# Graph network kernel: node stages with a ring of fetched rows, batch norm sums by chunk, layer norm by blocks

## The edit

Fetches in `pna_nodes` and `add_sums` read their indices straight from `end_i` and `out_end_i` into a ring of four chunks, and the loops over chunks are written out. In `pna_nodes` the rows are used in place: one multiplication by 1/degree for sum and square sum, the sign of the minimum moved into the weights, the mask moved into the last addition of `Y`. Batch norm's sums and sums of squares (of values shifted by the mean of the first chunk) are taken chunk by chunk in the loop. Scaling, residual, layer norm and store then go in seven blocks of 14 node tiles, with the scaling of six of them on GpSimd. `add_sums` takes layer norm and store of each chunk in its loop. In `gine_nodes` the bias b2 is a 65th row of W2, met by a row of ones in `hid`.

```diff
-        def pna_nodes():
+        def pna_nodes(table):
+            RING = 4
...
                     def _(pool):
-                        fetch(pool, r1, win, R, win_ready, fetched)
+                        for c in range(NCH):
+                            wait(pool, t_done, (c - RING + 1) * CH)
+                            for k in range(CH):
+                                m = c * CH + k
+                                pool.indirect_dma_start(R[:, c % RING, k, :], None, r1,
+                                                        bass.IndirectOffsetOnAxis(end_i[:, m:m + 1], 0)
+                                                        ).then_inc(fetched[c % RING], 16)
                         pool.tensor_tensor(X[:, :, :], X[:, :, :], H[:, :, :], ALU.add).then_inc(residual, 1)
+                        pool.wait_ge(bn, BN_STEPS)
+                        for k in range(1, WIDES):
+                            pool.tensor_tensor(Y[:, wide(k), :], Y[:, wide(k), :], wide_nodes(fac2), ALU.mult
+                                               ).then_inc(scaled, 1)
+                            pool.wait_ge(scaled, 2 * k - 1)
+                            pool.tensor_tensor(Y[:, wide(k), :], Y[:, wide(k), :], wide_nodes(off), ALU.add
+                                               ).then_inc(scaled, 1)
...
+                        def means(c):
+                            q = c % RING
+                            dve.wait_ge(fetched[q], (c // RING + 1) * (CH * 16))
+                            dve.tensor_tensor(R[:, q, :, 0:P], R[:, q, :, 0:P],
+                                              col["rdeg"][:, nodes(c)].unsqueeze(2).broadcast_to([P, CH, P]), ALU.mult
+                                              ).then_inc(mean_done, 1)
...
+                        for m in range(CH, NT + 2):
+                            linear(m, CH, NT)
+                            c = m // CH
+                            if m % CH == 2 and c <= NCH - 1:
+                                add_up(c - 1)
+                            elif m % CH == 3 and c + 1 < NCH:
+                                means(c + 1)
+                            elif m % CH == 4 and c + 1 < NCH:
+                                variance(c + 1)
+                            elif m % CH == 6 and c <= NCH - 1:
+                                add_up_squares(c - 1)
...
-                        step(dve.tensor_reduce(acc[:, :], Y[:, :, :].rearrange("p a f -> p f a"), AX.X, ALU.add))
-                        dve.wait_ge(bn_pe, 1)
-                        step(dve.tensor_scalar(mu[:, :], bank[4][:, 0:F], 1.0 / NODES, None, ALU.mult))
-                        step(dve.tensor_tensor(Y[:, :, :], Y[:, :, :], all_nodes(mu), ALU.subtract))
...
-                        step(dve.tensor_reduce(acc[:, :], SQ.rearrange("p a f -> p f a"), AX.X, ALU.add))
...
-                        step(dve.tensor_tensor(Y[:, :, :], Y[:, :, :], all_nodes(fac2), ALU.mult))
-                        step(dve.tensor_tensor(Y[:, :, :], Y[:, :, :], all_nodes(beta), ALU.add))
+                        step(dve.tensor_reduce(acc[:, :, :], S[:, :, :, :].rearrange("p s a f -> p s f a"), AX.X,
+                                               ALU.add))
...
+                        def front(k):
+                            wait(dve, scaled, 2 * k)
+                            dve.scalar_tensor_tensor(X[:, wide(k), :], Y[:, wide(k), :], 0.0, X[:, wide(k), :], ALU.max,
+                                                     ALU.add).then_inc(x_new, 1)
+                            dve.wait_ge(x_new, k + 1)
+                            step(dve.tensor_reduce(col["t0"][:, wide(k)], X[:, wide(k), :], AX.X, ALU.add))
+                            step(dve.tensor_scalar(col["mean"][:, wide(k)], col["t0"][:, wide(k)], 1.0 / F, None, ALU.mult))
+                            dve.tensor_tensor(H[:, wide(k), :], X[:, wide(k), :], per_node("mean", k), ALU.subtract
+                                              ).then_inc(centered, 1)
...
-                        step(dve.scalar_tensor_tensor(X[:, :, :], Y[:, :, :], 0.0, X[:, :, :], ALU.max, ALU.add))
+                        front(0)
+                        for k in range(1, WIDES):
+                            spread(k - 1)
+                            front(k)
+                            scale(k - 1)
+                        spread(WIDES - 1)
+                        scale(WIDES - 1)
...
                     def _(act):
...
+                        squares(0)
+                        roots(0)
+                        for m in range(NT):
+                            evacuate(m)
+                            c = m // CH
+                            if m % CH == 3 and c:
+                                y_squares(c - 1)
+                            if m % CH == 4 and c + 1 < NCH:
+                                squares(c + 1)
+                                roots(c + 1)
...
         def add_sums(table):
...
+                            dve.tensor_reduce(col["t0"][:, nodes(c)], X[:, nodes(c), :], AX.X, ALU.add
+                                              ).then_inc(summed, 1)
...
+                            dve.scalar_tensor_tensor(H[:, nodes(c), :], H[:, nodes(c), :], 0.0, per_node("rstd", c),
+                                                     ALU.max, ALU.mult).then_inc(normed, 1)
...
         def gine_nodes():
...
-                hid = tmp("hid", [F, 2, 4 * P])
+                hid = tmp("hid", [F + 1, 2, 4 * P])
...
-                        dve.tensor_tensor(X[:, :, :], X[:, :, :], b2[:, :].unsqueeze(1).broadcast_to([P, NT, F]),
-                                          ALU.add).then_inc(b2_done, 1)
+                        dve.memset(hid[F:F + 1, :, :], 1.0).then_inc(unit_row, 1)
...
-        pna_nodes()
-        norm(2, htab[1])
+        pna_nodes(htab[1])
         sum_edges()
-        add_sums()
-        norm(3, htab[2])
+        add_sums(htab[2])
```

More of the change, by code:

```diff
@@ L60 @@
 BIG = 1e30
+BN_STEPS = 13
 def wait(eng, s, value):
@@ L1389, in pna_nodes, with wide_nodes, per_node @@
                 accs = tmp("accs", [P, 3, F])
-                acc = tmp("acc", [P, F])
+                S = tmp("S", [P, 2, CH, F])
+                acc = tmp("acc", [P, 2, F])
                 mu = tmp("mu", [P, F])
+                mu_sq = tmp("mu_sq", [P, F])
+                var = tmp("var", [P, F])
                 fac = tmp("fac", [P, F])
                 fac2 = tmp("fac2", [P, F])
[L1395 to L1409, removed]
+                off = tmp("off", [P, F])
+                def wide_nodes(t):
+                    return t[:, :].unsqueeze(1).broadcast_to([P, WIDE, F])
+                def per_node(name, k):
+                    return col[name][:, wide(k)].unsqueeze(2).broadcast_to([P, WIDE, F])
                 with nc.Block() as block:
@@ L1442, in variance @@
[L1442 to L1489, removed]
                         n = [0]
@@ new lines, in variance, with linear @@
+                        def variance(c):
+                            dev = R[:, c % RING, :, F:2 * F]
+                            dve.wait_ge(mean_done, c + 1)
+                            dve.wait_ge(ms_done, c + 1)
+                            dve.tensor_tensor(dev, dev, ms[:, c % 2, :, :], ALU.subtract).then_inc(var_done, 1)
+                            dve.wait_ge(var_done, c * 2 + 1)
+                            dve.tensor_scalar(dev, dev, 0.0, None, ALU.max).then_inc(var_done, 1)
+                        def linear(m, first, end):
+                            if m < end:
+                                dve.wait_ge(y_done, m + 1)
+                                wait(dve, y_read, m - 2)
+                                dve.scalar_tensor_tensor(accs[:, m % 3, :], bank[y_bank[m % 4]][:, F:2 * F],
+                                                         col["amp"][:, m:m + 1], bias[:, :], ALU.mult, ALU.add
+                                                         ).then_inc(y_1, 1)
+                            k = m - 1
+                            if first <= k < end:
+                                dve.wait_ge(y_1, k + 1)
+                                dve.scalar_tensor_tensor(accs[:, k % 3, :], bank[y_bank[k % 4]][:, 2 * F:3 * F],
+                                                         col["att"][:, k:k + 1], accs[:, k % 3, :], ALU.mult, ALU.add
+                                                         ).then_inc(y_2, 1)
+                            k = m - 2
+                            if first <= k < end:
+                                dve.wait_ge(y_2, k + 1)
+                                dve.scalar_tensor_tensor(Y[:, k, :], bank[y_bank[k % 4]][:, 0:F],
+                                                         col["has"][:, k:k + 1], accs[:, k % 3, :], ALU.mult, ALU.add
+                                                         ).then_inc(y_read, 1)
@@ new lines, in add_up, with add_up_squares @@
+                        def add_up(c):
+                            dve.wait_ge(y_read, c * CH + CH)
```

(173 more changed lines are left out.)

138 lines of the change are left out of this document (61 added, 77 removed).

## The program it belongs to

```python
def _L1_gnn_ref(h, src, dst, W, b, gamma, beta):      # PNA aggregation
    ...
    degc = jnp.maximum(deg, 1.0)[:, None]
    mean = s / degc
    var = jax.nn.relu(s2 / degc - mean * mean)
    std = jnp.sqrt(var + EPS_STD)
    agg = jnp.concatenate([mean, mx, mn, std], axis=1)
    has = (deg > 0)[:, None]
    agg = jnp.where(has, agg, 0.0)
    logD = jnp.log(deg + 1.0)[:, None]
    amp = agg * (logD / AVG_D_LOG)
    att = agg * jnp.where(has, AVG_D_LOG / jnp.maximum(logD, 1e-12), 0.0)
    x = jnp.concatenate([agg, amp, att], axis=1)
    x = x @ W + b
    mu = jnp.mean(x, axis=0)
    v = jnp.var(x, axis=0)
    x = gamma * (x - mu) / jnp.sqrt(v + EPS_BN) + beta
    x = jax.nn.relu(x)
    return h + x
    ...
h = jnp.maximum(_layernorm(x, axis=-1), 0.0)
x = x + _L0_gnn_ref(edge_index, edge_type_9, h, L0_gnn_weights, L0_gnn_biases)
h = jnp.maximum(_layernorm(x, axis=-1), 0.0)
x = x + _L1_gnn_ref(h, src, dst, L1_gnn_W, L1_gnn_b, L1_gnn_gamma, L1_gnn_beta)
h = jnp.maximum(_layernorm(x, axis=-1), 0.0)
x = x + _L2_gnn_ref(h, edge_index)                    # sum over out-edges
h = jnp.maximum(_layernorm(x, axis=-1), 0.0)
x = x + _L3_gnn_ref(h, edge_index, edge_attr_32, ...) # ends in relu(h @ W1.T + b1) @ W2.T + b2
```

## Baseline

| | us |
|---|---|
| median of three runs | 7696.96 (7688.39 to 7697.41) |
| profiled execution, its own time | 7693.33 |
| span of the profile | 7691.6 |
| busy: POOL / DVE / PE / ACT | 5267.0 / 3269.7 / 1254.8 / 796.2 |

### Its profile

One profiled execution on the slowest core, in us unless ns is written; L12 is line 12 of the kernel. 1 busy time (PEld: TensorE's weight loads), 2 busy tenths in 40 slices (PEclk: granted clock), 3 DMA queues, 4 the chain that ended last, 5 costly groups with the idle time before them and its releaser, 6 DMA issues. The chain is left out here.

```text
span 7691.6 us, 63710 instructions
## 1 busy us (share of the span) xinstructions
PE 1254.8 (16%) x5607; PEld 1008.7 (13%) x5607; DVE 3269.7 (43%) x9536; ACT 796.2 (10%) x2386; POOL 5267.0 (68%) x5618
## 2 busy tenths in 40 slices
PE   0000830000000000510000000000033333333336
PEld 0000410000000000410000000000033333333333
DVE  9986864444444444652222222222233333333332
ACT  0001841111111111210000000000000000000001
POOL 5106657777777777627777777776577777777776
PEclk6555965555555555755555555555555555555555
DMA  1002013333333333212222222221122222222221
GB/s 47 6 21 60 0 65 127 128 128 129 126 129 127 129 127 129 79 35 52 52 52 53 52 52 52 52 53 48 41 65 65 65 66 65 65 65 66 65 65 44
DMA packets 366334, 547.51 MB, mean 71 GB/s; under 512 B 116158, under 2 KB 216638, under 8 KB 364673
## 3 DMA queue, kind: packets, MB, share of 16 engines
q1 hardware_dynamic: 198018, 361.11, 12.5%
q0 software_dynamic: 168000, 184.57, 12.3%
q10 hardware_dynamic: 288, 1.57, 0.1%
HBM read 217.13 MB, written 326.54 MB: 71 GB/s over the span
## 5 line engine op out<-in xcount | busy, mean ns | idle before, releaser
L1607 POOL DMA_INDIRECT G<-htab,win x1568 | 1494.5, 953 | 601.7 <-issue 476.0
L1307 POOL DMA_INDIRECT G<-htab,win x1568 | 1530.8, 976 | 523.3 <-issue 342.6
L1707 POOL DMA_INDIRECT G<-htab,win x1568 | 1493.3, 952 | 478.4 <-issue 416.3
L1721 PE MATMUL bank<-We,attr 33*128 33x64 f32 x3136 | 764.3, 422 | 1381.2 <-DMA attr<-attrT 1379.8
L1721 PEld LDWEIGHTS bank<-We,attr 33*128 33x128 f32 x3136 | 696.9, 324 | 1448.7 <-issue 820.8
L1241 PE MATMUL bank<-ident,Wo 128*128 128x128 f32 (+1 forms) x4 | 1.5, 414 | 4110.0 <-PEq L1298 2059.2
L1748 DVE TENSOR_TENSOR D<-G,bank 128x256 f32<-128x256 f32 x392 | 165.2, 421 | 1190.9 <-DMA G<-htab,win 1186.3
L1617 DVE COPY win<-row_src 128x4 int32 (+1 forms) x396 | 68.0, 172 | 1275.9 <-DMA G<-htab,win 1275.9
L1340 DVE SCALAR_TENSOR_TENSOR Wo<-Wo,gate_dst,G 128x128 f32<-128x128 f32 x1568 | 545.5, 348 | 19.2
L1344 DVE SCALAR_TENSOR_TENSOR Wo<-Wo,gate_max,G 128x128 f32<-128x128 f32 x1568 | 540.3, 345 | 0.1
L1241 PEld LDWEIGHTS bank<-ident,Wo 128*128 128x128 f32 (+1 forms) x4 | 0.6, 167 | 4110.6 <-issue 4110.6
(11 more groups left out here) (304 smaller groups left out, 2599.5 us busy)
## 6 DMA issues: line engine op xcount, KB each, us to landing
r<-Wo SPq DMA_DIRECT2D x392, 512.0 KB, 2.8
r<-Wo SPq DMA_DIRECT2D x784, 128.0 KB, 1.8
G<-htab,win POOLq DMA_INDIRECT x4704, 2.5
attr<-attrT SPq DMA_DIRECT2D x392, 64.0 KB, 1.9
htab<-HY SPq DMA_DIRECT2D x6, 1568.0 KB, 5.2
R<-r,win POOLq DMA_INDIRECT x294, 2.4
X<-x SPq DMA_DIRECT2D x1, 3136.0 KB, 10.8
out<-X SPq DMA_DIRECT2D x1, 3136.0 KB, 8.9
```

Of the source, the lines that this page charges most:

```text
L1307: pool.indirect_dma_start(G[:, g, k, F:2 * F], None, htab[0], bass.IndirectOffsetOnAxis(win[:, g, k:k + 1], 0)).then_inc(gathered[g], 16)
L1607: pool.indirect_dma_start(G[:, g, k, :], None, htab[1], bass.IndirectOffsetOnAxis(win[:, g, k:k + 1], 0)).then_inc(gathered[g], 16)
L1707: pool.indirect_dma_start(G[:, g, k, :], None, htab[2], bass.IndirectOffsetOnAxis(win[:, g, k:k + 1], 0)).then_inc(gathered[g], 16)
L1721: mm = pe.matmul(bank[b][:, k * F:k * F + F], attr[:, b, k * P:k * P + P], We[:, :], start=True, stop=True)
```

## Timing with the edit

The kernel now needs 0.79% less time.

The changed kernel takes 7631.14 us (7625.79 to 7633.11), the kernel before 7696.6 us in the same comparison: a ratio of 0.9921, 95% interval 0.9909 to 0.9933. That is 65 us less by the medians where 94 were forecast. The median lies just inside the upper end of the forecast range, 7632 us; the ratio lies just outside it (7632 / 7697 is 0.9916).

A forecast was written before the change was run, and what follows sets the result against it. Three stretches without edge-stage gathers were taken to stand alone on the path, so their savings count fully: 30 + 30 + 28 + 5.6 = 94 us, 7697 - 94 = 7603 us, 8 in 10 between 7580 and 7632.

The forecast's parts named there:

- Loop: Aggregation stage, first product to end of linear loop: 10.7 us a chunk instead of 12.9, 30 us less.
- The strongest way to the other side: Aggregation loop: added VectorE passes and blockwise exchange make a chunk 19 us, returning 116 us, near 7720; slower 0.02.
- 12.9 us a chunk: Aggregation loop before the change: 180 us read as 12.9 us for each of 14 chunks; a fetch needs 8.8.
- Tail: Aggregation stage, batch norm and layer norm after the loop: 93 us falls to about 63, 30 less.
- the collision of GpSimd with VectorE: Aggregation tail: scaling on GpSimd collides with VectorE, as a transfer stretched from 0.95 to 6.52 us; no separate size.
- Second node stage: Behind its last addition: 40 us becomes 12, only the last seven nodes left to normalize; 28 less.
- Output stage: The bias pass goes, and with it the stretched GpSimd transfer: 5.6 us less.

## Looking back

### Why the prediction was right in direction and short of a third of its gain

The main cause of the 65 us is the two norms: layer norm and store of the second node stage moved under its fetch (40.4 us behind the last addition to `X` became 7.1, and 5 of the 40.4 were the end of a block that is gone) and batch norm's reductions moved into the loop, with layer norm and store by blocks behind it (92.7 us became 69.0). Together they are 57 us of the 60.2 by which the two profiled spans differ; no run takes either back alone, so this rests on the two profiles. The main cause of the missing third is the linear loop, the one over chunks of seven node tiles that makes `Y`: it was to fall by 30 us and did not, 180.1 us before and 185.3 after.

- *Loop, forecast 10.7 us a chunk in place of 12.9: wrong, the step that failed.* The forecast took fewer VectorE multiplications, a ring of four slots and variances made ahead for nearer to the fetch's 8.8 us. But neither VectorE nor the fetch set the chunk: VectorE was busy 7.5 us of 11.8, and a chunk behind the last transfer took 11.8 us as well. ScalarE set it. It serves two chains in one program order: it evacuates TensorE's transposed tiles and works with VectorE on the standard deviation of the next chunk. The kernel before had ScalarE's waits for VectorE at two places; the change put them in one row: square the means, wait for VectorE's variance, take the root, and only then evacuate the tile that TensorE had ready. TensorE idled 3.4 to 3.7 us in every chunk, and in most chunks then ran at a lower granted clock, 0.85 over a usual one (the share of the 2.4 GHz level, part of the chunk being at 1.2 GHz). A chunk took 10.3 us where the clock stayed at 1.00 and 11.7 to 12.6 where it did not; before the change it took 10.2 to 10.8 and 11.1 to 12.2. With only the order changed, so that means, square, variance and root of the next chunk each fall beside evacuations, a chunk took 8.4 us, the clock stayed at 1.00, the loop fell from 185.3 to 148.4 us and the kernel to 7595.3; from the eighth chunk on the fetch then set the pace, at 8.8 us. That gain lay ready in the change's own loop.
- *The stop after the first chunk, put at nothing.* Batch norm's sums are shifted by the mean of the first chunk, and the pipeline waits for it: the first two chunks took 26.0 us and not 20.4. That makes up the 5.3 us by which the loop grew; behind them both loops take 159 to 160 us.
- *The clock, not priced at all.* With 20 idle transposes added in the wait of each chunk from the second on, the clock stayed at 1.00 and a usual chunk took 10.3 us; the loop fell by 16.6 us with more work in it. So of the 3.4 us between 11.8 and 8.4, the wait itself was 1.9 and the lower clock 1.5.
- *The strongest way to the other side (added VectorE passes and the exchange between the engines make a chunk cost 19 us): did not happen, though half of it named the right thing.* With sums and squares left out the loop took 181.5 us, within the 7.6 us by which two executions of one loop differ. The exchange between VectorE and ScalarE did hold the chunk, but it held it at 10.3 to 12.6 us, not 19.
- *12.9 us a chunk: mis-sized.* The forecast divided the 180 us by 14 chunks, but they held one fixed wait of about 13 us: a GpSimd addition of 13.4 us over the whole residual, during which one VectorE pass of 0.6 us took 13.6 (12.9 in the changed kernel). The change kept it. With the order changed and that addition left out as well, the loop took 13.9 us less.
- *Tail, forecast 63 us: 69.0.* The forecast had 33 us for five passes over the tile and 23 for small steps, statistics and the last store, which leaves 7 for the collision of GpSimd with VectorE. The pass itself is mis-sized: 1.09 us for a block of 14 node tiles where a seventh of the whole-tile pass would be 0.96, so 35 passes are 38 us. The collision was rightly named and priced at half: beside GpSimd's scaling the seven additions to `X` took 1.72 us on the mean instead of 1.09, and all stretched passes together lose about 15 us. The rest, 16 us (69 - 38 - 15), is less than the 23; that these two errors nearly cancel is luck. With all scaling on VectorE, 12 passes more, the tail was 67.6 us. The Trainium skill, page "SBUF — State Buffer", section "Who interferes with whom", says that VectorE with two SBUF inputs and a GpSimd instruction that reads SBUF exclude each other for a whole instruction, and that reductions are free of it; the traces agree, 2.90 us for a two-input pass beside GpSimd and 1.09 us for every reduction there.
- *Second node stage, forecast 12 us left: 7.1.* The last chunk's chain took 4.7 us from the last addition to the store (5485.52 to 5490.18) and the next stage began 2.4 us later.
- *Output stage, 5.6 us: 6.0.* Without the whole-tile bias addition (6.69 us on VectorE) the transfer that took 6.52 us beside it takes 0.95, as the others do.

What the runs leave open: why some chunks keep the upper clock with the same wait and others don't, which moves the loop by some us between runs; and how the tail's last 16 us divide.

### What to carry to other kernels

When no engine is busy for a whole period, look for the engine that stands in two chains at once, in one program order: here ScalarE evacuated TensorE's tiles and also served a ping-pong with VectorE for the next chunk. Taking three multiplications and a mask from VectorE left a chunk where it was, while spreading that ping-pong between the evacuations gave 37 us. Before a loop's length is divided by its chunks, look for single long instructions in it that belong to none of them. Work handed to GpSimd beside two-input VectorE passes was not free here: 12 passes on GpSimd cost VectorE about 15 us, and it needed no more to make them itself.

### What the runs showed of the hardware that was not expected

A granted clock can be held with useless work: 20 transposes, 2.35 us of work in a wait of 3.7 us, kept it at 1.00 where it averaged 0.85 in most chunks, and a node tile after the wait took 0.87 instead of 1.70 us. And a short VectorE pass can be held for almost the whole of a long one of GpSimd: 12.90 us in place of 0.61 beside an addition of 13.42 us that had begun 1.0 us earlier.
